# The first experts' rows return inside the 8-wide attention, and the 64-wide attention orders its sums and scores anew

### Which function is being tuned?

```python
x = x + 0.5 * L0_ffn(layernorm(x))      # 8 experts, the best 2 of each row, silu, gates from the two best
x = x + L0_attn(layernorm(x))           # 16 heads of 8; rotation depends on the batch row; full softmax
x = x + 0.5 * L0_ffn(layernorm(x))
x = x + 0.5 * L1_ffn(x)                 # attention over the batch, norm, 8 experts (best 1), norm
x = x + L1_attn(x)                      # 16 heads of 64, rotation by position, causal softmax, W_o1, relu, W_o2, norm
x = x + 0.5 * L1_ffn(x)

def L0_attn(x):                         # x is 4 x 512 x 128, float32
    q, k, v = (rope(heads(x @ W.T)) if W is not Wv else heads(x @ W.T) for W in (Wq, Wk, Wv))
    return merge(softmax(q @ k.T / sqrt(8)) @ v)
```

### What does the change do?

Three things. First, `silu_experts` of the first layer no longer loads its rows back: the loads, the gated adds, the norm, the transposes, the values and the projections all stand in the block of `attention8`, interleaved by groups, and `norm_turn` is not called there. The copies of key limbs are shared out anew between the queues of SP, GpSimd and ScalarE. Second, `k_one` is allocated ahead of the experts and filled by ScalarE (`set_keys`: zeros, and ones in the rows that carry the maxima, so that no DMA places them) before ScalarE's first copy of gathered rows. Third, in `heads64` the value sums come before the third score step, the copy of the reciprocals after the last exponentials, and two waits are added for reuse of the reciprocals. The core of the diff:

```diff
+def set_keys(act, ident, k_one):
+    for hh in range(PER):
+        at = LIMB * PARTS + HD8 * hh
+        act.activation(k_one[:, :, hh, :].rearrange("p g (a n) -> p g a n", n=P),
+                       ident[:].unsqueeze(1).unsqueeze(1).to_broadcast([P, HGROUPS, BANK // P, P]), ACT.Identity,
+                       scale=0.0, bias=ident[:, at:at + 1])
...
@@ sorted_experts
-        for g in range(GROUPS):
+        for g in range(GROUPS if returns else 0):
...
+        if idle_scalar is not None:
+            idle_scalar(act)
         copy_x(0)
         copy_x(1)
...
@@ attention8, sync
-            for hh in range(PER):
-                at = ONE_ROWS + HD8 * hh
-                sp.dma_start(k_one[at:at + 1, :, hh, :].bitcast(F32), one_row.rearrange("p a c n -> p (a c) n").bitcast(F32))\
-                  .then_inc(ones_placed, 16)
+            for g in range(GROUPS):
+                for k in range(K):
+                    t = slice(TILES * k + GROUP * g, TILES * k + GROUP * (g + 1))
+                    sp.dma_start(back[:, t, :], back_rows.rearrange("(t p) d -> p t d", p=P)[:, t, :]
+                                 ).then_inc(back_loaded[g], 16)
+                if g == 0:
+                    sp.dma_start(w_qk[:, 0, :], wk).then_inc(qk_loaded, 16)
+                    sp.dma_start(w_qk[:, 1, :], wq).then_inc(qk_loaded, 16)
+                    sp.dma_start(rope_sb[:], rope).then_inc(rope_loaded, 16)
+                if g == 1:
+                    sp.dma_start(w_v[:], wv).then_inc(v_loaded, 16)
...
@@ attention8, gpsimd
+            root(0)
+            root(1)
+            root(2)
             pool.wait_ge(high_done, 1)
             for c in range(PARTS):
                 if c == 2:
                     pool.wait_ge(first_low_done, 1)
-                place_k(pool, c, 0, 0, PER - 1, by_pool)
+                for hh in range(2, PER):
+                    place_k(pool, c, 0, 0, hh, by_pool)
+            root(3)
...
@@ attention8, tensor
+            turn_in(0)
             project(0)
             project(1)
-            pe.wait_ge(by_pool, BY_POOL)
+            turn_in(1)
+            values(0)
+            turn_in(2)
+            values(1)
+            AFTER = {1: (turn_in, 3), 2: (values, 2), 3: (values, 3)}
             for s in range(2 * PER):
                 top_scores(0, 0, s, at_start=True)
-                if s + 2 < len(ITEMS):
-                    project(s + 2)
+                if s in AFTER:
+                    AFTER[s][0](AFTER[s][1])
+                if s >= 3:
+                    project(s - 1)
+            project(len(ITEMS) - 1)
...
@@ attention8, scalar
+            normalise(0)
+            copy_in(0)
+            normalise(1)
+            act.wait_ge(rope_loaded, 16)
+            split(0)
+            split(1)
             act.wait_ge(high_done, 2)
             for c in (0, 2):
                 place_q(act, c, 0, 0)
-            for c in (0, 1):
-                place_k(act, c, 0, 0, 2)
+            copy_in(1)
             act.wait_ge(first_low_done, 2)
             place_q(act, 1, 0, 0)
-            place_k(act, 2, 0, 0, 2)
+            normalise(2)
+            copy_v(0)
+            copy_in(2)
+            copy_v(1)
+            normalise(3)
+            copy_in(3)
+            copy_v(2)
+            copy_v(3)
             for j in range(2, len(ITEMS)):
...
@@ attention8, vector
+            def add_back(g):
+
+                dve.wait_ge(back_loaded[g], 16 * K)
+                for k in range(K):
+                    for t in tiles(g):
+                        n = TILES * k + t
+                        last = dve.scalar_tensor_tensor(out=x[:, t, :], in0=back[:, n, :], scalar=gates[:, n:n + 1],
+                                                        in1=x[:, t, :], op0=ALU.mult, op1=ALU.add)
+                    last.then_inc(gated, 1)
+                    dve.wait_ge(gated, K * g + k + 1)
...
+            add_back(0)
+            measure(0)
+            add_back(1)
+            offset(0)
+            measure(1)
+            add_back(2)
+            offset(1)
+            measure(2)
+            first_low(0)
+            offset(2)
+            first_low(1)
+            add_back(3)
+            measure(3)
+            dve.wait_ge(cleared, 3)
+            top(0, 0, 0)
+            offset(3)
+            for s in range(1, 2 * PER):
                 top(0, 0, s)
...
@@ heads64, gpsimd
-        def spread(p):
+        def spread(p, first=False):
 
             pool.wait_ge(inverted, p + 1)
+            if not first:
+                pool.wait_ge(t_ready, 7 * p)
...
@@ heads64, tensor
-            scores(p, k, 2)
             if k == MIXED:
                 at, bank = ring_mix(b, 1)
                 mix2(at, bank, at - 1)
+            if k >= 2:
+                sums(p - 2, k - 2, *ring_sums(b, k, last))
             if k:
                 turn(p - 1, k - 1, 1, (0, 1))
-            if k >= 2:
-                sums(p - 2, k - 2, *ring_sums(b, k, last))
+            scores(p, k, 2)
+            if k:
+                turn(p - 1, k - 1, 1, (2,))
             if last < 2:
                 scores(p + 1, k + 1, 0)
             if k:
-                turn(p - 1, k - 1, 1, (2,))
                 spread_rec(p - 1, k - 1)
...
@@ heads64, scalar
                 copy_turned(p - 1, k - 1, 1)
+            exps(p, k, 2)
+            if k:
                 copy_rec(p - 1, k - 1)
-            exps(p, k, 2)
...
@@ heads64, vector
-            tops(p, k, 2)
             if k == MIXED:
                 copy_y(b, *ring_mix(b, 1))
             if k >= 2:
                 take_out(p - 2, k - 2, *ring_sums(b, k, last))
+            tops(p, k, 2)
```

More of the change, by code:

```diff
@@ L147, in norm_turn @@
               parts=None, first=None, loads=(), on_vector=None, on_pool=None, early=None,
-              on_scalar=None, each_scalar=None, router=None, ahead=()):
+              on_scalar=None, router=None, ahead=()):
     ps, ident = core.ps, core.ident
@@ L356, in _ @@
                 tok = slice(g * BANK, (g + 1) * BANK)
-                if each_scalar is not None:
-                    each_scalar(act, g)
                 act.wait_ge(turned, g + 1)
@@ L385, in __init__, with moe_sorted @@
         self.all = 16 * len(self.loads)
-def moe_sorted(core, name, src, acc, weights, wr, top2, xn=None, **norm):
+def moe_sorted(core, name, src, acc, weights, wr, top2, xn=None, late_gates=None, idle_scalar=None, **norm):
     with ExitStack() as ctx:
@@ L402, in moe_sorted, with sorted_experts @@
         with ExitStack() as c2:
-            sorted_experts(core, Stage(core, name + "_exp", c2), name, xn, acc, weights, logits, top2)
-def sorted_experts(core, st, name, xn, acc, weights, logits, top2):
+            return sorted_experts(core, Stage(core, name + "_exp", c2), name, xn, acc, weights, logits, top2,
+                                  late_gates, idle_scalar)
+def sorted_experts(core, st, name, xn, acc, weights, logits, top2, late_gates=None, idle_scalar=None):
     ps, ident = core.ps, core.ident
@@ L442, in sorted_experts @@
     if top2:
-        gates = st.sb("gates", [P, V])
+        gates = st.sb("gates", [P, V]) if late_gates is None else late_gates
         small = st.sb("small", [P, 4, TILES])
@@ L451, in sorted_experts @@
     y = st.sb("y", [P, YS, D])
-    back = st.sb("back", [P, V, D])
+    returns = late_gates is None
+    if returns:
+        back = st.sb("back", [P, V, D])
     names = ("chain", "column_zeroed", "are_chosen", "summed", "spread", "counted", "in_lanes", "inverted", "stepped",
@@ L742, in _ @@
                 link(last)
+    return back_rows
 HEADS8, HD8 = 16, 8
@@ L749, with attention8 @@
 LIMB, PARTS = PER * HD8, 3
-def attention8(core, name, x, wq, wk, wv, rope):
+def set_keys(act, ident, k_one):
[4 more added lines that the diff above has]
+                       scale=0.0, bias=ident[:, at:at + 1])
+def attention8(core, name, x, wq, wk, wv, rope, k_one, back_rows, gates):
     ps, ident = core.ps, core.ident
@@ L766, in attention8 @@
         v = st.sb("v", [P, TILES, D])
-        w_qk = st.sb("w_qk", [P, 2, D])
+        w_qk, w_v = st.sb("w_qk", [P, 2, D]), st.sb("w_v", [P, D])
+        stats, moments = st.sb("stats", [P, TILES, 6]), st.sb("moments", [P, TILES, 2])
+        rstd, shift_by = st.sb("rstd", [P, TILES]), st.sb("shift_by", [P, TILES])
         rope_sb = st.sb("rope", [P, B + 1])
@@ L770, in attention8 @@
         limbs = st.sb("limbs", [P, B, 2, 2, BANK], F32R)
-        k_one = st.sb("k_one", [P, HGROUPS, PER, BANK], F32R)
         q_all = st.sb("q_all", [P, HGROUPS, BANK], F32R)
@@ L778, in attention8 @@
         o_n = st.sb("o_n", [P, GROUP, PER, HD8])
-        names = ("cleared", "ones_placed", "projected", "high_done", "first_low_done", "low_done", "top_filled", "top_read",
+        K = 2
+        back = probs[:, 1, 0:2, :, :].rearrange("p a h (t d) -> p (a h t) d", d=D)
+        xn = probs[:, 1, 2, :, :].rearrange("p h (t d) -> p (h t) d", d=D)
```

(146 more changed lines are left out.)

### Where does the old version spend its time?

How to read it: one execution, slowest core, us unless ns; L and a number is a source line. 1 busy time by engine, 2 the same in 40 slices (tenths; PEclk the granted TensorE clock), 3 DMA queues, 4 the chain that set the end, 5 groups by cost and what they waited for, 6 DMA issues and landing times. The chain is left out here.

```text
span 1420.5 us, 21094 instructions
## 1 busy us (share of the span) xinstructions
PE 1074.9 (76%) x5898; PEld 716.6 (50%) x5898; DVE 822.5 (58%) x2056; ACT 600.1 (42%) x1450; POOL 519.5 (37%) x542
## 2 busy tenths in 40 slices
PE   3899269999995899355692769999898988455690
PEld 3677235555543677244471535555555554245470
DVE  5443537777745443587345657656656562596444
ACT  1233246767761233020132437657757574311131
POOL 3577230000002577264374233323323230363474
PEclk9999679999996799575696789999999999665695
DMA  5112211111104112610121222222222220500222
GB/s 178 36 51 53 73 37 30 28 30 29 27 0 149 36 53 52 208 66 5 52 53 48 76 74 73 77 57 77 74 59 74 59 75 16 197 13 4 58 52 71
DMA packets 76768, 87.99 MB, mean 62 GB/s; under 512 B 13312, under 2 KB 56064, under 8 KB 76432
## 3 DMA queue, kind: packets, MB, share of 16 engines
q1 hardware_dynamic: 68464, 70.44, 17.0%
q0 software_dynamic: 8032, 16.32, 4.5%
q10 hardware_dynamic: 192, 0.25, 0.1%
HBM read 42.09 MB, written 13.37 MB: 39 GB/s over the span
## 5 line engine op out<-in xcount | busy, mean ns | idle before, releaser
L1087 DVE TENSOR_REDUCE a_tops<-ps 128x2 fp32r<-128x1024 f32 x128 | 151.1, 1220 | 57.1 <-PE ps L907 55.9
L1048 ACT ACTIVATE a_probs<-ps 128x512 f32<-128x512 f32 x256 | 134.3, 603 | 63.9 <-PE ps L945 61.8
L1516 ACT ACTIVATE a_main_turned<-ps 128x384 f32<-128x384 f32 (+1 forms) x192 | 94.2, 525 | 117.7 <-PE ps L1411 66.6
L1505 ACT ACTIVATE a_main_probs<-ps,a_main_neg_top 128x512 f32<-128x512 f32 (+3 forms) x256 | 131.3, 532 | 20.1 <-DVE a_main_neg_top L1561 20.1
L1561 DVE CUSTOM_DVE_ANT_0 ps<-ps,a_main_mask_row 128x512 f32<-128x512 f32 (+3 forms) x256 | 119.0, 516 | 21.7 <-PE ps L1395 21.7
L1395 PE MATMUL ps<-a_main_k,a_main_q 64*128 64x128 f32 (+3 forms) x512 | 97.8, 480 | 37.2 <-ACT a_main_probs L1505 31.6
L1411 PE MATMUL ps<-ident,a_main_probs 128*128 128x128 f32 x640 | 96.0, 281 | 3.8 <-ACT a_main_turned L1516 2.2
L907 PE MATMUL ps<-a_k_one,a_q_all 96*128 96x512 f32 x256 | 91.9, 443 | 8.6 <-DMA a_k_one<-a_limbs 6.9
L945 PE MATMUL ps<-a_q_all,a_k_one 128*128 128x512 f32 x256 | 95.2, 434 | 3.0 <-ACT a_probs L1048 1.2
L1411 PEld LDWEIGHTS ps<-ident,a_main_probs 128*128 128x128 f32 x640 | 70.4, 141 | 46.4 <-ACT a_main_turned L1516 35.4
L1343 POOL TENSOR_TENSOR a_main_k<-a_main_k,a_main_swapped 128x512 f32<-128x512 f32 x32 | 40.6, 1269 | 132.3 <-DMA a_main_swapped<-a_main_part 132.3
(11 more groups left out here) (361 smaller groups left out, 2544.8 us busy)
## 6 DMA issues: line engine op xcount, KB each, us to landing
a_main_swapped<-a_main_part SPq DMA_DIRECT2D x256, 64.0 KB, 2.0
r_w<-in_L_W SPq DMA_DIRECT2D x16, 512.0 KB, 7.5
a_main_v_now<-a_v_all SPq DMA_DIRECT2D x32, 256.0 KB, 2.7
r_bias<-in_L_b SPq DMA_DIRECT2D x2, 2560.0 KB, 16.3
f0a_w<-in_L_W SPq DMA_DIRECT2D x8, 512.0 KB, 6.6
f0b_w<-in_L_W SPq DMA_DIRECT2D x8, 512.0 KB, 6.7
a_k_one<-a_limbs SPq DMA_DIRECT2D x186, 16.0 KB
a_q_all<-a_limbs SPq DMA_DIRECT2D x45, 64.0 KB
```

The source lines that it names most:

```text
L1048: act.activation(probs[:, k % 2, n % GROUP, n // GROUP, :], RING[score_at[n] % 3], ACT.Exp, scale=HD8 ** -0.5).then_inc(exped, 1)
L1087: dve.tensor_reduce(tops[:, k % 2, 2 * half:2 * half + 2, LIMB * PARTS + HD8 * hh], PTOP[half], AX.X, ALU.max, negate=True).then_inc(top_r ...
L1505: last = act.activation(probs[:, k % 2, hh, row:row + keys], PS[bank][:, hh, at:at + keys], ACT.Exp, scale=-1.0, bias=neg_top[:, k % 2, qc ...
L1516: act.activation(turned[:, turned_at(k, hh), row:row + size], PT[(7 * k + n) % 2][:, 0:size], ACT.Copy).then_inc(t_copied, 1)
```

### How long did it take before?

| | |
|---|---|
| median of 3 runs | 1422.34 us |
| the profiled execution | 1422.29 us, span 1420.5 us |
| busy, share of the span | PE 76%, VectorE 58%, PE weight load 50%, ScalarE 42%, GpSimd 37% |
| mean granted clock of TensorE | 0.864 |
| 150 to 160 us | PE 0.00 us busy, VectorE 7.25 us, clock 0.50 |
| 190 to 200 us | PE 4.92 us busy, VectorE 2.35 us, ScalarE 1.26 us, clock 0.50 |

### Faster or slower?

New time over old: 0.9716, so faster.

The changed kernel has a median of 1380.92 us (1380.35 to 1384.62, 4 runs) against 1421.9 for the kernel before in the same runs: ratio 0.9716, 95% interval 0.9696 to 0.9737, 41 us less. The profiled execution took 1380.62 us, span 1378.8.

The account below looks back on a forecast made before the run. The prediction took a serial handover to bound the first 8-wide attention, and TensorE with one wait a pair the 64-wide: 1422.3 - 19 - 24 = 1379. It predicted 1380 us, 8 times in 10 between 1365 and 1399.

Parts of the forecast that it names:

- The heads: 64-wide attention: with the moves, the 2.8 us scores-to-exponentials chain fits under 3.3 us of TensorE work; 0.8 us over 31 pairs, about 24 us.
- The 8-wide attention: First 8-wide attention: a serial handover sets the time; rows cut into four groups start projections earlier, gaining 19 us.
- the first group's adds: Start of the 8-wide attention: weighted adds of the first of four row groups done near 154.5 us.
- the first split: 8-wide attention: ScalarE first splits a projection near 163.5 us, where before it was 186.53.
- the gain at the last split: 8-wide attention: ScalarE ends its splits near 188.5 us rather than 207.3, giving the 19 us.
- The clears: 8-wide attention: the four 1.9 us clears of the keys move to where ScalarE waits for the ordering of rows.
- The feared case: 64-wide heads: scores about 2.4 us later uncover maxima and exponentials; 1.5 us in 32 pairs costs 48 us, 1451; slower 0.04.

### Why was the prediction right, and where its steps missed?

The forecast was 1380 us (1365 to 1399), by 19 us at the 8-wide attention and 24 us in the 64-wide heads; the kernel took 1380.92. The larger part, and the main cause, is the heads: with the changed heads alone the kernel took 1397.63 us against 1422.45. Each pair of heads made TensorE wait 0.90 us for exponentials that ScalarE took up late; without that wait a pair takes 9.68 us instead of 10.51. The smaller part is the earlier start of the 8-wide attention: 17.8 us by the profile of the changed kernel, 13.4 by the median with this part alone (1409.07 us).

**The heads, forecast 24 us: right in cause and size, unexplained in one point.** The forecast was that, with the value sums ahead of the last scores and the copy of the reciprocals behind the exponentials, the chain from scores to exponentials (2.8 us) would fit under the TensorE work behind those scores (3.3 us). In the changed kernel the chain is 2.8 us (scores at 860.98, exponentials done at 863.82) and the work 3.46 (next scores at 864.44). What it left open is that the two moves are not alike. The copy's move alone gave 16.3 us (1406.12), as it takes 0.6 us of ScalarE work out of the chain: TensorE's wait fell from 0.90 to 0.36 us a pair. The order alone, with the copy left ahead, cost 4.9 us (1427.34): the copy then waits 1.16 us for transposes that now stand later, TensorE waits its 0.90 us as before, and its other work in a pair grows from 9.61 to 9.75 us. Behind the moved copy the same order is worth another 8.5 us (1406.12 to 1397.63).

**The 8-wide attention, forecast 19 us: right within 1.2 us in the changed kernel, but by luck, as two errors met.** The step that failed is the estimate that the first group's adds end near 154.5; they end at 158.66 (156.34 + 2.32). It took it that the loads start as early as before. They stand in the next block now, and that block opened at 152.6, not at 147.6 when SP was ready, since GpSimd's drain behind its last scatter lasts 7.78 us; before, the same drain ran under the loads and adds. So the first split (ScalarE's first copy of a projection into limbs) came at 168.01 and not at 163.5, and the last ended at 193.55 and not at 188.5. The other error was to count the gain at the last split (207.3 to 188.5). Before, 4.3 us lay between it and the first exponentials (207.34 to 211.6), 2.31 of them a wait for the transposed maxima, because VectorE's maxima came after the splits; now it is 1.95 us (193.55 to 195.5), since the maxima are done first. And 1.7 us more came by the first scores of the 64-wide attention (16.1 to 17.8), where the granted clock was 1.00 from 200 us on and had been 0.83 from 210 to 230 us before.

**The clears, forecast to leave the chain:** where the change puts them they are not seen to delay the experts, whose last scatter starts at 145.06 us (145.65 before). Moved to GpSimd in the kernel before they brought 2.9 us in the time and 1.2 us at the first split, with a collision of VectorE and GpSimd that ate about 1 us and a lower granted clock that ate about 0.9. By this estimate of some 3 us, moving them is a small part of the 17.8; the rest, the earlier start of the groups and the clock, is found by subtraction and was not run alone.

**Not foreseen at all: the clock at the start of the 8-wide attention.** With the same instructions up to there, the kernel with the 8-wide part alone had a granted clock of 0.64 where the changed kernel had 0.85 (180 to 190 us) and reached its last exponentials 5.7 us later (415.8 against 410.1), 0.5 us of it from before the first split. Issuing the loads in the experts' block again, under GpSimd's drain, brought the first split forward by 1.87 us (166.14) and the first exponentials by 0.2, because matmuls on the way ran at 1.2 GHz that the changed kernel ran at 2.4 (the first four top scores took 2.05 us against 1.16); the time stayed (1380.47 us). Why the clock rose later there was not tested, so part of the 17.8 us is the clock's, and the split is not settled.

The feared case, scores moved so late that maxima and exponentials lie bare, did not come: behind them lay 3.46 us of TensorE work. With the order alone, and the copy left ahead, the exponentials do lie bare, but by the 0.90 us a pair of the kernel before and not by 1.5 us more.

### What carries over to other kernels?

When an engine in a software pipeline waits a fixed time each turn, list what the releasing engine does ahead of the late work: work nobody needs yet belongs behind it, and an order that makes room paid here only with that move. Moving work across a block's end lays open whatever the block's last engine still has to finish, so read the drains at the boundary before counting from the last useful instruction. A gain of two microseconds ahead of a stretch where TensorE's clock is still low may not survive it; look at the end of the stage, not at its first instruction.

### What did the runs show of the hardware?

- GpSimd's drain after its last indirect scatter lasts 7.78 us in the changed kernel, counted from 144.7 (7.79 in the kernel before, and 7.78 with the loads issued under it), while the scattered rows had landed by 147.5, when SP's wait for them ended.
- VectorE and GpSimd can exclude each other: a 128x128 normalisation that takes 0.34 us took 7.03 us while GpSimd set four tiles to zero (7.05 us). The Trainium skill, "SBUF — State Buffer", section "SBUF: two separate sides", states that the two share one pair of ports as an exclusive lock: of a GpSimd instruction and a VectorE instruction in a two-port mode, the one that starts first has the pair for its whole instruction. The trace agrees that VectorE stood still (GpSimd began at 169.94, VectorE at 170.03), but does not show which mode the normalisation ran in; and it stood through all four memsets, not through one.
- The granted clock differed between two programs with the same instructions in the stretch: 0.98 against 0.67 in 170 to 180 us, with TensorE busy 5.24 and 4.71 us in the ten before. A third program, with the loads issued under the drain, was busy for 7.12 us in the ten before and had 0.67 too; these runs do not show what decides it.
